# Turning a tile of int16 values as pairs in 32-bit words, with half as many transposes

### What is the reference?

```
h   = x @ W.T + 0.5 * (x @ A[label]) @ B.T          # x: 8 x 512 x 2048, W: 2048 x 2048, rank 32
qh  = round(h / s_h),  s_h  = max|row of h| / 127   # int8, a scale for each row
qw2 = round(W2 / s_w), s_w  = max|row of W2| / 127  # int8, a scale for each output column
out = x + (qh @ qw2.T) * s_h * s_w
```

### What was edited?

Two neighbouring int16 values of a row of y are taken as one 32-bit word. A product with a float32 identity turns 128 words, so 8 products turn a tile, 4 into each bank. A bank then holds, at each word, the values of columns 2n and 2n + 1 side by side; the conversions separate them into two chunks. The host lays W2 out so that chunk pairs have even and odd columns. The array on the device keeps its shape `[pairs, 128, 2]`.

```diff
-        ident_half = sb("ident_half", [P, P], BF16, 256)
+        ident_words = sb("ident_words", [P, P], F32, 512)
...
-            nc.gpsimd.tensor_copy(ident_half[:, :], ident[:, :]).then_inc(constants_ready, 1)
+            nc.gpsimd.tensor_copy(ident_words[:, :], ident[:, :]).then_inc(constants_ready, 1)
...
             def take_early(t):
                 act.wait_ge(y_early_turned, t + 1)
-                copy(y_turned[t][:, 0:C // 2, :].rearrange("p c n -> p (c n)"),
-                     banks[2 * (t % 2)][:, :].bitcast(I16), ACT.Copy).then_inc(y_early_taken, 1)
+                copy(y_turned[t][:, 0:C // 2, :].rearrange("p (g i) n -> p g n i", i=2),
+                     banks[2 * (t % 2)][:, :].bitcast(I16).rearrange("p (g n i) -> p g n i", n=P, i=2), ACT.Copy
+                     ).then_inc(y_early_taken, 1)
...
             def take_late(t):
                 dve.wait_ge(y_late_turned, t + 1)
-                v.tensor_copy(y_turned[t][:, C // 2:C, :].rearrange("p c n -> p (c n)"),
-                              banks[2 * (t % 2) + 1][:, :].bitcast(I16)).then_inc(y_late_taken, 1)
+                v.tensor_copy(y_turned[t][:, C // 2:C, :].rearrange("p (g i) n -> p g n i", i=2),
+                              banks[2 * (t % 2) + 1][:, :].bitcast(I16).rearrange("p (g n i) -> p g n i", n=P, i=2)
+                              ).then_inc(y_late_taken, 1)
...
                     pe.wait_ge(ready, count)
-                    into = banks[bank + h][:, :].bitcast(BF16).rearrange("p (c n) -> p c n", n=P)
-                    for m in range(C // 2):
-                        c = h * C // 2 + m
-                        last = nc.tensor.transpose(into[:, m, :], y_whole[t][:, c * P:(c + 1) * P].bitcast(BF16),
-                                                   ident_half[:, :])
+                    into = banks[bank + h][:, :].rearrange("p (g n) -> p g n", n=P)
+                    words = y_whole[t][:, :].bitcast(F32)
+                    for m in range(PAIRS // 2):
+                        g = h * PAIRS // 2 + m
+                        last = nc.tensor.transpose(into[:, m, :], words[:, g * P:(g + 1) * P], ident_words[:, :])
                     last.then_inc(turned, 1)
...
-    w2_in = np.ascontiguousarray(w2.reshape(D // P, P, C // 2, 2, P).transpose(0, 4, 2, 1, 3).reshape(D // P, P, C * P))
+    w2_in = np.ascontiguousarray(w2.reshape(D // P, P, C // 2, P, 2).transpose(0, 3, 2, 1, 4).reshape(D // P, P, C * P))
```

### What does the profiler show before the change?

The page is one execution under the profiler, slowest core; times in us unless marked ns, Lnnn a source line. Parts: engine busy times, 40 slices in busy tenths (PEclk is TensorE's granted clock), DMA queues, the critical chain, the costliest instruction groups (busy, mean ns, idle before and its releaser), DMA issues.

```text
span 257.4 us, 3028 instructions; the slowest of 8 cores (256.3 to 257.4 us)
## 1 busy us (share of the span) xinstructions
PE 248.7 (97%) x1154; PEld 183.5 (71%) x1154; DVE 187.0 (73%) x218; ACT 97.0 (38%) x123; POOL 20.8 (8%) x29
## 2 busy tenths in 40 slices
PE   1999999999999999999999999999999999999994
PEld 1788877568888888888888888888886644444444
DVE  2444557598797987997987985997278559998434
ACT  3533642117636235654244276221535302022100
POOL 0330001100100300301101100011000000200000
PEclk9999999999999999999999999999999999999999
DMA  6879899955939839759657659631449621122222
GB/s 156 215 229 248 259 274 272 342 169 165 279 94 293 269 82 269 264 150 260 237 185 215 220 183 230 210 112 41 163 163 290 244 81 53 72 81 81 84 81 81
DMA packets 19966, 47.65 MB, mean 185 GB/s; under 512 B 2352, under 2 KB 2608, under 8 KB 19440
## 3 DMA queue, kind: packets, MB, share of 16 engines
q1 hardware_dynamic: 19872, 47.20, 60.1%
q0 software_dynamic: 80, 0.26, 0.3%
HBM read 43.25 MB, written 4.19 MB: 184 GB/s over the span
## 4 chain that ended last, share of the span: by engine, by line
PE 97%; DMA 1%; DVE 0%; ACT 0%; SPq 0%; issue 0%
PE bank L493 22%; PE bank L494 22%; PE bank L495 22%; PE bank L576 21%; PE bank L532 3%; PE bank L492 1%; PE bank L562 1%; DMA x_raw<-x_turned 1%; PE bank L502 1%; PE bank L508 1%; PE bank L505 1%; PE bank L539 0%; ACT x_split L293 0%; DVE result L445 0%; DVE result L450 0%; SPq L217 0%
## 5 line engine op out<-in xcount | busy, mean ns | idle before, releaser
L493 PE MATMUL bank<-w_split,x_split 128*128 128x512 f32 x252 | 98.6, 391 | 0.0
L494 PE MATMUL bank<-w_split,x_split 128*128 128x512 f32 x252 | 98.1, 389 | 0.0
L495 PE MATMUL bank<-w_split,x_split 128*128 128x512 f32 x252 | 98.1, 389 | 0.0
L300 ACT ACTIVATE w_split<-w_raw 128x512 fp32r<-128x512 f32 x68 | 43.1, 634 | 99.0 <-PE bank L495 72.6
L369 DVE TENSOR_TENSOR w_split<-w_raw,w_split 128x512 fp32r<-128x512 f32 x64 | 43.8, 684 | 41.4 <-ACT w_split L300 41.2
L576 PE MATMUL bank<-w_ints,y_turned 128*128 128x512 bf16 (+1 forms) x272 | 55.8, 366 | 0.0
L493 PEld LDWEIGHTS bank<-w_split,x_split 128*128 128x128 f32 x252 | 47.5, 188 | 11.1 <-issue 0.8
L495 PEld LDWEIGHTS bank<-w_split,x_split 128*128 128x128 f32 x252 | 47.4, 188 | 9.9
L494 PEld LDWEIGHTS bank<-w_split,x_split 128*128 128x128 f32 x252 | 47.5, 188 | 9.7
L576 PEld LDWEIGHTS bank<-w_ints,y_turned 128*128 128x128 bf16 x272 | 26.5, 98 | 28.2
L306 ACT ACTIVATE w_ints<-w_ints 128x2048 bf16<-128x2048 int16 x16 | 30.5, 1904 | 26.9 <-DVE w_ints L406 26.9
(11 more groups left out here) (42 smaller groups left out, 76.2 us busy)
## 6 DMA issues: line engine op xcount, KB each, us to landing
w_raw<-w SPq DMA_DIRECT2D x68, 256.0 KB, 5.2
w_raw<-w SPq DMA_DIRECT2D x32, 512.0 KB, 7.0
x_raw<-x_turned SPq DMA_DIRECT2D x16, 256.0 KB, 4.7
x_again<-x SPq DMA_DIRECT2D x4, 1024.0 KB, 8.1
out<-result SPq DMA_DIRECT2D x15, 256.0 KB, 2.0
out<-result SPq DMA_DIRECT2D x2, 128.0 KB, 1.9
labels<-label SPq DMA_DIRECT2D x1, 0.5 KB, 3.3
a_raw<-lora_a,a_row POOLq DMA_INDIRECT x1, 5.3
```

The costliest lines, as they stand in the source:

```text
L300: copy(w_split[:, i % SPLIT, 0, :], w_raw[:, i % RAW, :], ACT.Copy).then_inc(w_high_ready, 1)
L493: mm(bank[:, :], x_split[:, t, 0, c, :], w_split[:, s, 0, :], start=c == 0, stop=False)
L494: mm(bank[:, :], x_split[:, t, 0, c, :], w_split[:, s, 1, :], start=False, stop=False)
L495: return mm(bank[:, :], x_split[:, t, 1, c, :], w_split[:, s, 0, :], start=False, stop=False)
```

### How fast was the old version?

| | |
|---|---|
| time, median of 3 runs | 260.06 us (260.0 to 260.1) |
| profiled execution: its time, its span | 259.25 us, 257.4 us |
| granted TensorE clock, all cores | 0.999 to 1.000 |
| PE, DVE, ACT busy | 97%, 73%, 38% of the span |
| chain that ended last | PE 97% |
| turns (L562), 128x128 bf16, x64 | 219 ns each, pipelined |
| DVE multiplication of L406, 2048 elements, strided | 2283 ns each |
| ACT copy out of a bank (L319), 1024 elements | 1.02 us each |

### What happened to the run time?

New time over old: 1.0319, so slower.

| | before | with the change |
|---|---|---|
| time, median | 260.03 us (259.69 to 260.10, 4 runs) | 268.14 us (267.91 to 268.74, 4 runs) |
| ratio of the times, 95% interval | | 1.0319 (1.0279 to 1.0358) |
| profiled execution: its time, its span | 259.25 us, 257.4 us | 268.38 us, 266.6 us |
| granted TensorE clock of the cores | 0.999 to 1.000 | 0.986 to 1.000 |
| DVE, ACT busy | 187.0, 97.0 us | 201.6, 111.9 us |

The change costs 8.1 us. VectorE and ScalarE are each busy some 15 us longer, and the groups of the page after the change show where that went. In these rows stand the count, the busy time and the mean of one, and then the idle time before.

What follows compares the result with a forecast made beforehand. The prediction took TensorE to bound the last quarter, with only the turns' 3.60 us on the path able to change. Turns at 3.46 us, 0.1 us less, and hidden copies gave 260.0 us, no measurable change, range 258.3 to 261.7 us.

Steps and rivals of the forecast that it cites:

- The turns: Turns of y on TensorE, last quarter: 32 float32 products at about 108 ns, 3.46 us in place of 3.60, 0.1 us less.
- a float32 turn at 161 ns: Rival, turns of y: load not overlapped or several passes, 161 ns or more each, 1.6 us more, 261.6 us; slower had 0.30.
- at 56 ns: Opposite rival, turns of y: load at a column a cycle, pitch stays 56 ns, 1.8 us less, 258.3 us; faster had 0.27.
- The copies: Copies out of the banks, writing every second element 256 bytes away: VectorE's estimated at 1.2 us, from 0.69 for 1024 elements.
- Stays hidden: Copies before the second product: first ended at 194.57, product began at 196.95, so half a microsecond more each stays hidden.

### Why was the prediction wrong?

The forecast was 260.0 us, no change; 268.14 us was measured, 8.1 us more and outside the range.

**The turns: right in their time.** The forecast was that loading 128 float32 columns takes about 108 ns, sets the pitch of the turns, and makes 32 of them cost 3.46 us where 64 of bf16 cost 3.60. In the changed kernel 8 took 0.89 us, 111 ns each. With both copies made to write in order, and the float32 turns kept, the turns took 3.49 us in all and the kernel 260.12 us, ratio to the kernel before 0.998 (0.9961 to 0.9999). Half as many products, each with twice the pitch, are worth a tenth of a microsecond. That the load sets this pitch is argued and not shown: the product itself grew too, from 219 to 272 ns, and no run separates the two. Neither of the rivals that the prediction named, a float32 turn at 161 ns or at 56 ns, took place. The Trainium skill ("TensorE: Matmul & The Clock Gate", section on the weight-path perf modes) says that the fast loading of weights is not used for float32; this trace agrees in direction, with 140 ns for one float32 load of a turn and 98 ns for one of bf16.

**The copies: the step that failed.** The prediction put VectorE's copy at 1.2 us, "if it falls to the rate of its strided multiplication", and had no price for ScalarE's. They took 4.9 and 5.0 us, where they had taken 0.69 and 1.02. That multiplication (2283 ns for 2048 elements) reads with a stride but writes its output in runs of 128; the new copy does the reverse, and it is the writing that is slow. With the same elements written in runs and the bank read at every second element, the copies took 1.22 us on VectorE and 1.02 on ScalarE. In the change's order, 2-byte elements by turns 256 bytes apart, an extra copy that reads the bank in one run took 4.73 us on VectorE and 4.74 on ScalarE. So 1.2 us came out as the price of reading this bank with a stride, which is partly luck, as the multiplication reads float32 values, and it was put on scattered writing, which costs four times as much. The Trainium skill ("SBUF — State Buffer", Specifications) says that SBUF has lines of 16 bytes and that each crossing to a new line pays a penalty, with two hits in a line needed for the full rate. The runs agree on the 16 bytes (pairs 8 bytes apart took 1.22 us on VectorE, pairs 16 bytes apart 4.71). They differ on the two hits: a step of 8 bytes, two 2-byte elements to a line, took 2.42 us on VectorE and 2.43 on ScalarE, where the plain copies took 0.69 and 1.02.

**"Stays hidden": failed with it.** The prediction said that slower copies would stay hidden, and weighed each against the 2.4 us between the first copy's end and the second product. At 1.22 us, with the writing in order, the copies did stay hidden: TensorE had no wait. Four microseconds more (4.9 in place of 0.69) did not fit there. It also left out that VectorE works in order and has the rest of W2 to quantize behind these copies: 4 x 4.2 = 16.7 us of extra work in its queue put off the last conversion of W2 from 239.10 to 246.13 us. The conversion had had about 1.2 us to spare. TensorE waited 3.3 us for it, and 1.9 and 1.3 us earlier, behind the first copies. That this is VectorE's loss is shown by repairing one engine at a time: with only VectorE's copy slow the kernel took 268.25 us, with only ScalarE's slow 261.69 us, beside 260.41 us for the kernel before in the same measurement. Less extra work did fit: the kernel before, with slow copies on both engines for the last two of its four tiles alone, took 260.49 us in its one run.

**The clock: not thought of.** After the wait of 3.3 us the granted clock was 0.50 for about 6 us on the slowest core, and 14 products took 6.08 us where the full clock needs 3.0. That is 3.1 of the 9.2 us by which the slowest core's span grew. All eight cores waited 3.3 to 3.4 us there, but two of them kept the clock at 1.000; their spans were 262.6 and 262.8 us, the shortest of the eight. What made the difference is open.

The main cause of the measured outcome is then the order of writing in the two copies out of the banks, VectorE's above all: 1024 two-byte elements by turns 256 bytes apart, at 4.6 ns each in place of 0.7 on VectorE. With both copies writing in order, all of the 8.1 us is gone.

### What carries over to other kernels?

When a change alters an access pattern, price reading and writing apart, and take the price from a row that does the same on the same side. Two-byte elements should be written so that neighbours in time fill a 4-byte word (0.68 and 1.06 us for 1024 on VectorE in two such orders); two that only share 16 bytes, with a step of 8 bytes, still took 2.42. Where data must be taken apart, put the stride on the reading side. Ask of every engine off the path what stands in its queue behind the part that grows, for two slow copies fitted here while four did not, and an idle TensorE can pay a second time in clock, as on six of eight cores here.

### What did the runs show of the hardware that was not expected?

- The price of writing 1024 two-byte elements from a bank to SBUF goes by the order, and for scattered orders is nearly the same on VectorE and ScalarE: in runs 0.69 and 1.02 us, with a step of 4 bytes 1.30 and 1.32, of 8 bytes 2.42 and 2.43, of 16 bytes 4.7 on both.
- Pairs by turns 8 bytes apart took 1.22 us on VectorE and 1.00 on ScalarE, pairs 16 bytes apart 4.71 on VectorE.
- Whole 4-byte words scattered in the same way took 1.07 us for 512, 2.1 ns each, against 4.6 ns for a 2-byte element. Pairs of bf16 neighbours, each pair filling one word, by turns in the two halves of the area, took 1.06 us for 1024 elements.
- Reading a bank at every second 2-byte element cost ScalarE nothing (1.02 us) and VectorE 0.53 us (1.22 in place of 0.69).
- After the same wait of 3.3 to 3.4 us at the same place, the granted clock of TensorE fell to 0.50 on six cores and stayed at 1.00 on two, in the changed kernel and again with only VectorE's copy slow.
